# Attention and feed-forward block on 8 cores: key copies of head groups 1 to 3 in transfers of 2048 columns in place of 1024

### Which function is being tuned?

```python
# x: (1, 2048, 128) float32; 16 heads of 8; hidden size 512
def attn(x, Wq, bq, Wk, bk, Wv, bv, Wo, bo):
    q = x @ Wq.T + bq; k = x @ Wk.T + bk; v = x @ Wv.T + bv      # split into 16 heads
    q = q * cos + rotate_half(q) * sin
    k = k * cos + rotate_half(k) * sin
    scores = einsum('bhqd,bhkd->bhqk', q, k) / sqrt(8) + causal
    out = einsum('bhqk,bhkd->bhqd', softmax(scores), v)
    return out @ Wo.T + bo

def ffn(x, w1, s1, w2, s2, h1, hs1, h2, hs2, w3, s3):
    h = silu(x @ w1.T * s1) * (x @ w2.T * s2)
    h = gelu(h @ h1.T * hs1)
    h = gelu(h @ h2.T * hs2)
    return h @ w3.T * s3

x = x + layernorm(attn(layernorm(x)))
x = x + layernorm(ffn(layernorm(x)))
```

### What does the change do?

The key copies of groups 1 to 3 span all 2048 columns instead of 1024: six copies of 128 KB for each of these groups instead of twelve of 64 KB. The loop that issues them runs over the stretches of the group, one instead of up to two. Group 0 keeps its copies of 512 columns. The number of semaphores of kp_loaded and the waits on them follow KEYS_LOAD, so that the first maxima of a group wait for all its columns.

```diff
 ORDER = [(0, 0), (0, 1), (1, 1), (2, 1), (3, 1), (1, 0), (2, 0), (3, 0)]
-KEYS_LOAD = [CH] + (G - 1) * [T // OWN]
+KEYS_LOAD = [CH] + (G - 1) * [T]
...
                 if u < len(ORDER):
                     g, j = ORDER[u]
-                    for i in range(j + 1):
+                    for i in range(T // KEYS_LOAD[g]):
                         if g > 0 and (g, i) not in spread_done:
                             sp.wait_ge(kp_ones, g)
                             spread(g, i)
```

### What does the profiler show before the change?

One profiled execution on the slowest core, in us unless ns is written; L12 is line 12 of the kernel. 1 busy time (PEld: TensorE's weight loads), 2 busy tenths in 40 slices (PEclk: granted clock), 3 DMA queues, 4 the chain that ended last, 5 costly groups with the idle time before them and its releaser, 6 DMA issues.

```text
span 163.4 us, 3537 instructions; the slowest of 8 cores (157.3 to 163.4 us)
## 1 busy us (share of the span) xinstructions
PE 121.4 (74%) x1333; PEld 85.5 (52%) x1333; DVE 97.5 (60%) x259; ACT 66.9 (41%) x116; POOL 65.4 (40%) x114
## 2 busy tenths in 40 slices
PE   6448298695997897000599999998899869898960
PEld 2123244383654755000477676765768644797960
DVE  5560866896777688000077889786784634495322
ACT  3250257573420275000046647485564650367130
POOL 8640340269120000079994420401342623999101
PEclk9956759999655579555555999999978996999997
DMA  4999951112466645699000000000000000000001
GB/s 119 149 109 244 252 134 41 40 44 48 82 106 100 108 84 97 148 263 351 5 0 0 4 0 6 4 0 4 0 4 0 4 4 0 0 0 0 4 0 32
DMA packets 8194, 10.59 MB, mean 65 GB/s; under 512 B 1329, under 2 KB 4914, under 8 KB 8178
## 3 DMA queue, kind: packets, MB, share of 16 engines
q1 hardware_dynamic: 8178, 10.37, 29.0%
HBM read 7.09 MB, written 0.13 MB: 44 GB/s over the span
## 4 chain that ended last, share of the span: by engine, by line
PE 22%; SPq 21%; DVE 16%; POOL 14%; issue 10%; DMA 10%; ACT 4%; POOLq 1%; DVEq 0%; ACTq 0%
SPq L437 18%; DMA X<-in_x 7%; DVE added L1070 7%; PE PS L644 5%; POOL h_high L890 5%; PE PS L577 4%; POOL h_low L886 4%; PE PS L621 3%; DMA w<-in_w 3%; DVE mpart L1073 3%; PE PS L583 3%; PE PS L524 2%; POOL w_high L890 2%; ACT XN L736 1%; POOL rstd L906 1%
## 5 line engine op out<-in xcount | busy, mean ns | idle before, releaser
L791 ACT ACTIVATE PR<-PS 128x1024 f32<-128x1024 f32 (+3 forms) x48 | 36.9, 810 | 28.3 <-PE PS L621 27.8
L644 PE MATMUL PS<-PR,V 128*9 128x128 f32 (+7 forms) x768 | 23.7, 267 | 15.9 <-POOL PR L899 15.9
L577 PE MATMUL PS<-KP,QB 64*128 64x512 f32 x80 | 33.1, 575 | 0.8 <-DVE mpart L1070 0.4
L1073 DVE TENSOR_REDUCE mpart<-PS 128x1 f32<-128x512 f32 x48 | 30.5, 684 | 3.9 <-PE PS L577 3.7
L899 POOL TENSOR_SCALAR_AFFINE_SELECT PR<-PR 128x64 f32<-128x64 f32 x64 | 14.7, 259 | 35.6 <-ACT PR L791 35.4
L644 PEld LDWEIGHTS PS<-PR,V 128*9 128x9 f32 x768 | 16.5, 98 | 22.2 <-issue 18.5
L621 PE MATMUL PS<-QB,KP 64*128 64x256 f32 (+3 forms) x192 | 25.7, 328 | 0.2 <-DVE QB L1084 0.2
L1070 DVE CUSTOM_DVE_ANT_0 added<-PS,maskb 128x512 f32<-128x512 f32 x32 | 22.1, 692 | 5.4 <-PE PS L577 1.2
L621 PEld LDWEIGHTS PS<-QB,KP 64*128 64x128 f32 x192 | 20.6, 225 | 3.1 <-ACT PR L791 0.7
L577 PEld LDWEIGHTS PS<-KP,QB 64*128 64x128 f32 x80 | 14.2, 227 | 8.8 <-DVE mpart L1073 4.2
L1084 DVE SCALAR_TENSOR_TENSOR QB<-PS,QB 128x256 fp32r<-128x256 f32 x8 | 3.4, 425 | 22.0 <-PE PS L583 22.0
(11 more groups left out here) (111 smaller groups left out, 176.4 us busy)
## 6 DMA issues: line engine op xcount, KB each, us to landing
h<-in_h SPq DMA_DIRECT2D x2, 1024.0 KB, 9.4
KP<-Khigh SPq DMA_DIRECT2D x24, 64.0 KB, 2.3
X<-in_x SPq DMA_DIRECT2D x4, 256.0 KB, 8.4
cos<-in_cos SPq DMA_DIRECT2D x4, 256.0 KB, 8.5
sin<-in_sin SPq DMA_DIRECT2D x4, 256.0 KB, 8.2
KP<-Klow SPq DMA_DIRECT2D x12, 64.0 KB, 2.3
KP<-Khigh SPq DMA_DIRECT2D x16, 32.0 KB, 2.0
w<-in_w SPq DMA_DIRECT2D x1, 512.0 KB, 5.1
```

The lines of the kernel that those rows point to most:

```text
L577: last = nc.tensor.matmul(tile, queries, KP[rows, g, c * CH:(c + 1) * CH], start=True, stop=True)
L644: last = nc.tensor.matmul(PS[SLOT * h:SLOT * h + VW, OB, q0:P], V[:, kt, g * HG + h, :], weights, start=(kt == 0), stop=(kt == HBLOCKS * ( ...
L791: nc.scalar.activation(PR[:, s % PRING, :, :, :].rearrange("p m (k b) c -> p (m k) (b c)", k=KPS)[:, :, 0:width], PS[:, bank:bank + PAIRS_ ...
L1073: nc.vector.tensor_reduce(dst, tile, AX.X, ALU.max).then_inc(ring_used, 1)
```

### How fast was the old version?

| what | value |
|---|---|
| time, median of 3 runs | 165.6 us (164.22 to 166.55) |
| the profiled execution | 165.47 us, span of its slowest core 163.4 us |
| spans of the 8 cores | 157.3 to 163.4 us |
| TensorE busy | 121.4 us, 74% |
| VectorE busy | 97.5 us, 60% |
| ScalarE busy | 66.9 us, 41% |
| GpSimd busy | 65.4 us, 40% |
| SyncE's queue in the chain that ended last | 21%, of it line 437 (the key copies) 18% |

### Did it help?

Change in run time: -7.0%.

| | before | after |
|---|---|---|
| time, median | 165.7 us (164.22 to 166.55) | 154.6 us (154.08 to 155.13) |
| ratio | | 0.930, 95% interval 0.924 to 0.937 |
| span of the slowest core in the profiled execution | 163.4 us (core 6) | 152.0 us (core 4) |
| GpSimd's wait for w12, slowest core | 22.0 us | 12.2 us |
| TensorE's stop behind the cuts, slowest core | 15.2 us | 5.6 us |

By the ratio the kernel takes 7.0% less time. TensorE's stop behind the cuts is the time that it stands idle in line 644 until GpSimd has made the causal cuts. The trace of the kernel after with the weights issued early, the last experiment, is read on cores 0 to 3, as in that execution one die was slower than the other, and of its five times only one is of an undisturbed chip. The engines' instruction order is the same on TensorE, VectorE, ScalarE and GpSimd; only SyncE's queue has 18 copies less.

A forecast was written before the change was run, and what follows sets the result against it. The prediction took w12's late load in SyncE's queue, which delays GpSimd's cuts and stops TensorE, as the bound. Sum: 165.6 - 10 (w12 earlier) - 1 (clock) = 154.6 us, range 151.5 to 158.0.

The forecast's parts named there:

- The queue costs by the copy, not by its bytes: SyncE's queue: 18 copies fewer at 0.63 us per issue save 11.3 us, if 128 KB costs no more than 64 KB.
- The DMA engines give part of it back: Key copies ahead of w12: engines full at about 169 GB/s, copies take about 14 us, w12 lands 9 to 11 us earlier.
- The stop and the cuts: GpSimd's causal cuts move from 78.77 us to 68 to 70 us; 4 to 6 us of TensorE's 15.2 us wait stay.
- The clock: TensorE's 13 us after the long wait, at granted clock 0.58: a shorter stop may return 0 to 3 us, counted as 1.
- Group 1's first columns land later: Key copies of group 1: the first columns come some 1 us later, which nothing needs yet.
- The way to no gain: SyncE's queue costs by bytes, 1.2 us per 128 KB, or DMA engines limit: near 165.5 us; chance within 2% 0.05.

The follow-up runs named there:

- the last experiment: Loads of w12 and h1 issued behind the copies of group 1, ahead of those of groups 2 and 3, against the kernel after: 154.0 us, ratio to before 0.936.

### Why was the prediction right, and where a step of it missed?

The main cause: the load of the first feed-forward weights (w12) stood in SyncE's queue behind 36 key copies, and GpSimd, in its fixed order, held back the causal cuts that TensorE needs until these weights had landed and six halves of weights were split. With 18 copies less, the load is issued 12.6 us earlier in the mean of the cores (62.9 to 50.3 us from the span's start), GpSimd uses it 10.2 us earlier (67.6 to 57.3), and with it the cuts and TensorE's work behind them move up by as much. TensorE's stop shrank from 13.9 to 4.9 us. The mean span of the cores fell by 10.8 us (160.8 to 150.0 us), and the time, that of the slowest core, from 165.7 to 154.6 us.

Two runs show the cause from both sides. With the loads of w12 and of the next weights, h1, moved ahead of the key copies of groups 2 and 3, and all 36 small copies kept, the kernel took 156.9 us. With the 18 large copies kept and 18 idle DMAs put between them and w12, it took 163.4 us. The kernel before took 165.4 us beside them.

Point by point:

- **The queue costs by the copy, not by its bytes.** The prediction took 0.59 us of issue for a copy of 128 KB, as for one of 64 KB, and 11.3 us saved. The slowest core of the trace after has a median of 589 ns for the issues, and the queue saved about 12.0 us: 12.6 less the 0.6 us by which the first key copy started earlier in that execution. Of these, 11.8 us lie in the copies of groups 1 to 3 (23.8 to 12.0 us). The saving was a little larger than forecast, by two things that the prediction did not have. With the gaps between them the 18 large copies cost 0.67 us each in the mean of the cores, the first 18 small ones 0.63. The last 18 small ones had cost 0.70, as on every core one of the issues between 54 and 59 us took 1.2 to 2.0 us and a gap of 0.45 us stood near it; the shorter row of copies ends before that place. SyncE's timeline of core 6 of the kernel before (start us, us) has a pair of issues in 2.15 us where such a pair took 1.22, and a gap behind it:

```profile
55.05 1.22 SPq L437 DMA_DIRECT2D KP<-Klow  x2
56.32 2.48 SPq L437 DMA_DIRECT2D KP<-Khigh  x4
58.84 2.15 SPq L437 DMA_DIRECT2D KP<-Klow  x2
61.44 2.40 SPq L437 DMA_DIRECT2D KP<-Khigh  x4
```

What holds the queue there stays open; with 18 idle DMAs behind the large copies it came again, at the same place in the row of issues.

- **The DMA engines give part of it back.** The prediction took 169 GB/s as the rate of full engines and expected w12 to land 9 to 11 us earlier. Measured: share 1.00 at 157 GB/s on the slowest core, so the estimate was 8% high. From its issue to its first use w12 took 7.0 us in the mean of the cores instead of 4.6, and that use came 10.2 us earlier. On the slowest core it took 7.25 us to land, and with the 18 idle DMAs between the key copies and it 4.93 us, so the loss is the backlog. The Trainium skill, page "DMA: Bandwidth & Descriptors", section "Queues, rings and completion order", says that on each DMA engine the descriptors of one issuing queue are consumed in ring order; by that, a load issued behind queued copies waits for them, and this trace agrees (7.25 against 4.93 us).
- **The stop and the cuts.** The prediction left 4 to 6 us of the stop and put the cuts at 68 to 70 us. Measured: 4.9 us in the mean and 5.6 on the slowest core, and the cuts at 67.8 us on core 6, which had them at 78.8 before; that is just ahead of the range.
- **The clock: this step missed.** The prediction counted 1 us (0 to 3) because TensorE ran its first 13 us after the long stop at a granted clock of 0.58, and a shorter stop might give that back. It did not. After a stop of 5.6 us instead of 15.2, the slowest core's 68 to 80 us still ran at 0.50, the lower of the two levels, 1.2 GHz. On every core, before and after, the first 6 us behind the stop ran at 0.50 to 0.52, and the first 12 us at 0.61 before and 0.60 after in the mean of the cores. From 80 to 140 us the clock was then 1.00 on the slowest core, where a stretch as long had 0.94 on that of the kernel before (0.97 against 0.95 in the means of the cores, over the 60 us that begin 12 us behind the stop):

```profile
92.00:152.00 60.00, 54.20 (x817) 40.75 (x816) 41.85 (x114) 32.15 (x55) 26.43 (x59) 0.94 0.01 2
```

The stretch from the first cut after the stop to the scaling of w3 near the end, with the same work in it, took 70.9 us in the mean of the cores against 71.3. So of the 1 us counted for the clock at most 0.4 us came.

- **What the 10.8 us are made of.** In the means of the cores: 12.6 us of earlier issue less 2.4 us of longer way to w12's use make 10.2, and 0.4 us behind the cuts and 0.2 us at the end make 10.8. The forecast had 10 and 1 in these places. But 0.6 of the 10.2 us are the earlier start of the first key copy (21.8 to 21.2 us from the span's start) and 0.2 us lie in the copies of group 0, which the change leaves as they were. Nothing shows that these 0.8 us, or the 0.6 us behind the cuts, are its doing; that leaves 9.4 us for it. Counted on TensorE the stop gave 9.0 us and not 10.2, as TensorE also came to it 1.2 us earlier. That the predicted 154.6 us met the measured 154.6 us to a tenth is therefore partly luck.
- **Group 1's first columns land later.** The prediction put them 1 us later and said that nothing needs them yet. In the mean of the cores the first 1024 columns had landed 5.4 us after the group's first issue, and now all 2048 have after 7.6 us. In the trace after, no wait for the tile KP is recorded on TensorE, so that held.
- **The way to no gain** was a cost by bytes, 1.2 us for each issue of 128 KB, or DMA engines that were already the limit. The first did not occur. The second did in part: it took 2.4 us in front of w12's use, and the DMA engines are now full while the copies run. With w12 and h1 moved ahead of the key copies of groups 2 and 3 in the kernel after, the time was 154.0 us, no gain beyond the noise, and on one core the last key copy was used 8.7 us after its issue ended.

### What carries over to other kernels?

When a chain runs through dozens of equal DMA issues, look for what stands behind them in the same queue and who waits for it: here no wait of TensorE for the keys is recorded, the weights behind them were late. Joining copies saves issue time per copy until the DMA engines are full, so divide the bytes per second by the share of busy time first to see how much of the saving will stay. An engine with a fixed order, as GpSimd here, turns a late load that nobody needs yet into a stop of TensorE, because urgent small work stands behind it. Here that work was the cuts; no run put them ahead of the halves.

### What did the runs show of the hardware?

- Issue time on SyncE's queue hardly depends on size for these copies: mostly 0.51 to 0.59 us for 32 KB, and a median of 0.59 us for 64 KB and for 128 KB on the slowest cores, all from 16 partitions. The 18 idle DMAs of 1 KB, read from HBM, have a median of 0.42 us; with their gaps and one issue of 1.95 us they took 10.5 us together.
- Copies from SBUF to SBUF over 16 partitions fill the DMA engines at 157 GB/s (share 1.00) on the slowest core, 149 to 165 GB/s over the eight. In the same trace the weight loads from HBM over 128 partitions reach 378 GB/s at share 1.04 in 58 to 64 us. Bytes of the one are more than twice as dear as bytes of the other:

```profile
58.00:64.00 6.00, 4.12 (x68) 2.68 (x66) 5.10 (x11) 3.53 (x5) 5.09 (x4) 0.94 1.04 378
```

- TensorE's granted clock was 0.94 in these 6 us while TensorE came to its stop, and 0.50 in the 12 us of unbroken work that followed the stop: a stop of 5.6 us instead of 15.2 did not spare the slow stretch after it.
